# A second staging buffer for the weight loads of the second-half K and V sweeps

### What is the reference?

```python
def polymax(x):                     # in place of softmax
    # x > 0: x**2 + 1;  -100 <= x <= 0: 1 - 0.01 x;  all / 1000
    ...
qkv = layernorm(x) @ W_attn         # x: (4, 4096, 1024), W_attn: (1024, 3072)
q, k, v = jnp.split(qkv, 3, axis=-1)        # 16 heads of 64
att = jnp.einsum('bhid,bhjd->bhij', q, k) / 8
att = polymax(jnp.where(causal, att, -jnp.inf))
y = jnp.einsum('bhij,bhjd->bhid', att, v)
x = x + y.transpose(0, 2, 1, 3).reshape(B, T, C) @ W_proj
P = layernorm(x) @ U1               # rank 256
x = x + gelu(P @ V1 + b1) @ U2 @ V2 + b2
```

### What was edited?

`p4_sweep` gets a second staging tile at byte 20,480 of `poolD`. Tiles alternate between the two, and the load of tile `dc` waits for the cast of tile `dc - 2` instead of that of tile `dc - 1`. The loads of tiles 0 and 1 both wait for the VectorE work ahead of the sweep.

```diff
         def p4_sweep(colbase, is_v):
             entry_T = b.cnt["T"]
             casts = []
-            wstage4b = view(poolD, 16384, F32, [128, 1024])
+            stages4 = [view(poolD, 16384, F32, [128, 1024]),
+                       view(poolD, 20480, F32, [128, 1024])]
             for dc in range(DC):
-                b.wait("sync", "V", casts[-1] if casts else b.cnt["V"])
-                dd = b.dma(wstage4b[:, :],
+                b.wait("sync", "V", casts[dc - 2] if dc >= 2 else b.cnt["V"])
+                dd = b.dma(stages4[dc % 2][:, :],
                            W_attn[dc * 128:(dc + 1) * 128, colbase: colbase + 1024])
                 b.wait("vector", dd, 16)
                 b.wait("vector", "T", entry_T)
                 casts.append(b.op("vector", lambda e, o=wkvb[:, dc, :],
-                                  s=wstage4b[:, :]: e.tensor_copy(o, s), inc="V"))
+                                  s=stages4[dc % 2][:, :]: e.tensor_copy(o, s), inc="V"))
             wready = b.cnt["V"]
             b.wait("tensor", "V", wready)
```

### What does the profiler show before the change?

The page is one execution under the profiler, slowest core; times in us unless marked ns, Lnnn a source line. Parts: engine busy times, 40 slices in busy tenths (PEclk is TensorE's granted clock), DMA queues, the critical chain, the costliest instruction groups (busy, mean ns, idle before and its releaser), DMA issues.

```text
span 2111.7 us, 22621 instructions; the slowest of 8 cores (2095.7 to 2111.7 us)
## 1 busy us (share of the span) xinstructions
PE 1296.8 (61%) x6880; PEld 469.4 (22%) x6880; DVE 1256.7 (60%) x2171; ACT 760.6 (36%) x1074; POOL 0.2 (0%) x4
## 2 busy tenths in 40 slices
PE   3423286478667776767672927666775551468886
PEld 0001032243222221111110413322221220023332
DVE  4557433334899999999992323488997233344422
ACT  1100000001677777778770000176775000043333
POOL 0000000000000000000000000000000000000000
PEclk8655597799556667777785969855666785579898
DMA  5445201200000000000002020000001443001111
GB/s 164 159 120 198 80 20 60 79 1 1 1 1 1 1 1 1 1 1 1 1 1 80 8 73 1 1 1 1 1 1 31 155 151 102 0 0 41 40 41 40
DMA packets 37398, 87.68 MB, mean 42 GB/s; under 512 B 1953, under 2 KB 7330, under 8 KB 37282
## 3 DMA queue, kind: packets, MB, share of 16 engines
q1 hardware_dynamic: 30562, 75.75, 11.1%
q10 hardware_dynamic: 6720, 10.49, 1.6%
HBM read 77.85 MB, written 8.39 MB: 41 GB/s over the span
## 4 chain that ended last, share of the span: by engine, by line
PE 40%; DVE 28%; issue 16%; DMA 10%; ACT 4%; DVEq 1%; SPq 0%; ACTq 0%
DVE poolD L769 15%; DMA poolD<-W_attn 6%; PE ps L804 5%; PE ps L735 3%; PE ps L1135 3%; PE ps L940 3%; PE ps L925 3%; PE ps L636 3%; PE ps L1041 3%; PE ps L658 3%; PE ps L1155 3%; PE ps L616 3%; ACT poolD L756 2%; DVE poolD L782 2%; DMA poolD<-W_proj 2%
## 5 line engine op out<-in xcount | busy, mean ns | idle before, releaser
L756 ACT ACTIVATE poolD<-ps 128x1024 bf16<-128x1024 f32 (+3 forms) x640 | 560.8, 901 | 855.1 <-PE ps L735 671.1
L769 DVE SCALAR_TENSOR_TENSOR poolD<-poolD 128x1024 bf16<-128x1024 bf16 (+3 forms) x640 | 646.9, 1057 | 45.0 <-ACT poolD L756 23.3
L804 PE MATMUL ps<-poolD,poolA 128*64 128x512 bf16 (+3 forms) x1280 | 312.1, 472 | 227.4 <-DVE poolD L769 117.2
L735 PE MATMUL ps<-poolB,poolA 64*128 64x512 bf16 (+3 forms) x1280 | 286.5, 474 | 33.8 <-ACT poolD L761 16.4
L804 PEld LDWEIGHTS ps<-poolD,poolA 128*64 128x64 bf16 x1280 | 94.0, 119 | 420.2 <-issue 420.2
L1147 ACT ACTIVATE poolC<-ps,sb_b1s 128x512 bf16<-128x512 f32 x128 | 87.8, 687 | 120.1 <-PE ps L1135 72.8
L761 ACT ACTIVATE poolD<-ps,consts 128x256 bf16<-128x256 f32 x256 | 124.1, 485 | 0.0
L735 PEld LDWEIGHTS ps<-poolB,poolA 64*128 64x128 bf16 x1280 | 65.2, 102 | 239.3 <-issue 238.1
L812 PE MATMUL ps<-poolD,poolA 128*64 128x128 bf16 x512 | 86.7, 306 | 0.0
L1135 PE MATMUL ps<-poolC,poolB 128*128 128x512 bf16 x256 | 80.7, 401 | 5.2 <-DVE poolC L1120 1.5
L616 PE MATMUL ps<-poolC,poolD 128*128 128x512 bf16 x256 | 57.6, 389 | 42.0 <-DVE poolD L595 42.0
(11 more groups left out here) (100 smaller groups left out, 1145.6 us busy)
## 6 DMA issues: line engine op xcount, KB each, us to landing
poolD<-x_t SPq DMA_DIRECT2D x8, 2048.0 KB, 9.9
poolA<-x_t SPq DMA_DIRECT2D x8, 2048.0 KB, 9.8
poolD<-W_attn SPq DMA_DIRECT2D x12, 1024.0 KB, 5.0
poolD<-W_attn SPq DMA_DIRECT2D x16, 512.0 KB, 3.6
poolC<-x_own_t SPq DMA_DIRECT2D x8, 1024.0 KB, 6.0
y<-poolC SPq DMA_DIRECT2D x4, 2048.0 KB, 7.0
poolD<-W_proj SPq DMA_DIRECT2D x8, 512.0 KB, 3.8
poolD<-U ACTq DMA_DIRECT2D x5, 512.0 KB, 4.5
```

The source lines that it names most:

```text
L735: e.matmul(o, l, r, skip_group_check=True, start=True, stop=True, tile_position=tp),
L756: e.activation(o, i, AF.Relu), inc="S")
L769: e.scalar_tensor_tensor(o, i, 0.01, i, ALU.add, ALU.mult),
L804: e.matmul(o, l, r, skip_group_check=True, start=st, stop=True, tile_position=tp),
```

### What were the times without the change?

| what | value |
|---|---|
| timed runs | 2110.55 and 2153.04 us, median 2131.79 us |
| profiled execution, its own time | 2113.23 us |
| its span (slowest core, core 3) | 2111.7 us |
| the other cores' spans | 2095.7 to 2106.4 us |
| mean granted TensorE clock, core 3 | 0.724 of full speed |
| PE busy | 1296.8 us, 61% of the span |
| DVE (VectorE) busy | 1256.7 us, 60% |
| ACT (ScalarE) busy | 760.6 us, 36% |
| chain that ended last, DMA poolD<-W_attn | 6% of the span |
| issues poolD<-W_attn of 512 KB | 16, median 3.6 us from issue to landing |

### Faster or slower?

Run time went down by 1.1%.

The kernel after takes 2091.18 us (median of 14 runs) against 2113.84 us (13 runs of the kernel before, the two of the table above among them). The ratio is 0.9894, 95% interval 0.9864 to 0.9923, so it is faster by 22.4 us, with 16.3 to 28.7 us by the interval (0.0106, 0.0077 and 0.0136 of 2113.84).

A forecast was written before the change was run, and what follows sets the result against it. The prediction took the two load prologues, before the K and V sweeps, to bound the kernel, not an engine at work. The FFN stream's pace gave 25.9 us, raised to 27; 2113.2 - 27 gives 2086 us, range 2074 to 2106.

The forecast's parts named there:

- the prologues set the end: Before the K and V sweeps' first matmuls: TensorE's idle 37.5 and 36.9 us lies wholly on the path.
- The pace of a tile, 2.69 us: Weight loads of both sweeps: step falls from 4.54 us to the FFN stream's 2.69, saving 13.0 us a sweep.
- 27 us in place of 25.9: W_attn loads of both sweeps: at least as good as the FFN stream, so 27 us saved, not 25.9.
- Full overlap, a step of 2.27 us: Weight loads of both sweeps: halving the 4.54 us step would save 15.9 us a sweep, 31.8 us in both.
- The rival, a clock falling in the second attention half: Attention half after the sweeps: granted TensorE clock falls from 0.59 to 0.50, costing some 33 us, kernel near 2119 us.

### Why was the prediction right, and where it was a little off?

**The main cause.** The weights of each second-half sweep came in eight loads of 512 KB, each a round trip of about 3.65 us that waited for the cast of the tile before. The start of that chain in the kernel before, K sweep, core 3 (start, length, what):

```profile
1116.48 3.71 DMA poolD<-W_attn
...
1120.29 0.70 DVE poolD L912
...
1121.07 3.65 DMA poolD<-W_attn
```

In those 36 us TensorE and ScalarE did nothing, and VectorE only the eight casts, 5.55 us. With two staging buffers the chain of each sweep holds five loads instead of eight, and first issue to first matmul falls from 36.0 to 24.1 us. TensorE's waits ahead of the two sweeps fell by 23.5 us in the mean of the eight cores, and the kernel by 22.4 us (16.3 to 28.7). With the second buffer in the K sweep alone the kernel took 2098.73 us, ratio 0.9956, about half of the gain; with a third buffer and load 1 sent out together with load 0, three loads in each chain, it took 2072.32 us, ratio 0.9832, or 35.4 us of 2107.45, and the waits had fallen by 35.6 us.

**That the prologues set the end: right, to within 3.3 us.** The prediction took TensorE's idle time before the two sweeps as lying on the path in full. In three of the timed kernels the timed gain and the fall of the waits agree within 2 us: 22.4 and 23.5 us with the change, 25.7 and 27.5 us with load 1 sent out together with load 0, 35.4 and 35.6 us with three buffers. For the K sweep alone they are 9.3 us (6.1 to 12.4) and 12.6 us.

**The pace of a tile, 2.69 us: nearly right, with one step missing.** The prediction took the step of a tile with two buffers from a load stream that the kernel already had, that of the FFN weights, and by it saved 7 x (4.54 - 2.69) = 13.0 us a sweep; 11.9 us came. After the second cast the tiles do go at 2.51 us ((1138.10 - 1123.03) / 6). But the first step takes 4.52 us, because load 1 waits for cast 0: the count it waits for is read inside the loop, after cast 0 was added to it. The prediction counted seven overlapped steps, and six are. That step costs 1.8 us a sweep, and the faster pace of the six others gives 1.1 back. The last 0.3 us is in the step before: the 31.78 us from which 4.54 was taken hold the last issue's own 0.33 us, so the step was 4.49. With the count taken ahead of the loop, the prologue fell by another 2.4 to 2.7 us to 21.7 and 21.4 us, and the kernel took 2081.99 us, ratio 0.9878.

**27 us in place of 25.9, because the sweeps should do at least as well as the FFN stream: right in the pace, lost in the first step.** The rise of 1.1 us had no row behind it, but the pace bore it out, 2.51 against 2.69 us a tile. With load 1 sent out together with load 0, as the prediction had counted it, the waits fell by 27.5 us and the kernel by 25.7. With the change as it was made they fell by 23.5 and 22.4, and the predicted 2086 us is 5 us under the measured 2091.18, inside the range of 2074 to 2106. The FFN stream is also no exact twin: in the kernel before ScalarE's queue issues it, and from 1722 to 1768 us 4368 of its 5531 packets are under 2 KB, against 128 of 1153 in the K sweep. Whether that makes it slower no run shows.

**Full overlap, a step of 2.27 us: not reached, and rounds grow as they get fewer.** The prediction named it as the most that two buffers could give, 31.8 us for both sweeps. One load in flight lands in 3.65 us; in the kernel after the median of a load in the K sweep is 4.4 us, with three buffers 5.2 us. A round (prologue / loads in its chain) is 36.1 / 8 = 4.5 us before, 24.1 / 5 = 4.8 us after, 21.7 / 4 = 5.4 us with load 1 sent out together with load 0, 19.3 / 3 = 6.4 us with three buffers. So each round saved is paid back in part. An estimate from the rows fits a pair of loads: of 3.65 us, 1.31 us is the tile's own passage (the pace measured with all eight K loads in flight) and 2.3 us does not grow with size; a load sent 0.4 us behind another waits for most of the other's passage too, 3.65 + 1.31 - 0.4 = 4.6 us. The second load of the first pair, sent out together with load 0, took 4.63 us. The estimate does not carry over to three buffers: there the second load took 6.12 us in the K sweep and 5.78 us in the V sweep of core 3. What the other cores' loads add was not separated, and why rounds grow stays open to that extent.

**The rival, a clock falling in the second attention half: did not happen.** The prediction priced it at 33 us. The granted clock in 130 us of that half was 0.61 after and 0.59 before, and the half took 263.9 and 263.7 us on core 3.

### What carries over to other kernels?

Where a stage waits for all of a chain of loads, count the loads that follow each other in the chain of waits, and multiply by a whole round (here 4.5 us, of which the tile's own passage is 1.3 by the estimate above): a buffer is worth the rounds it takes away, less what the remaining ones grow by. Larger tiles in one buffer take rounds away as well: in the first-half projections of this kernel four serial loads of 1 MB took 25.9 us, where two buffers of 512 KB, in the same room, took 24.1 in the sweeps. Tiles of 1 MB were not tried in the sweeps themselves. After such a change look at the first two steps of the timeline, too: if the second load does not go out with the first, it may be waiting, as here, for a count that was taken too late.

### What did the runs show of the hardware that was not expected?

In a run with eight staging tiles in the K sweep, one queue, that of SyncE, carried eight loads of 512 KB in flight at 1.31 us each on core 3, 524,288 B / 1.31 us = 400 GB/s, and the issues cost 0.34 to 0.48 us each, 3.74 us from the first to the end of the last. Core 5 had the same eight loads in 1129.49 - 1118.02 = 11.47 us from first to last cast, 1.64 us a tile. Both cores from the DMA view of that run, K prologue, GB/s in 40 equal slices, first core 3 (1108 to 1124 us):

```profile
GB/s 0 0 0 0 20 133 92 236 369 440 410 420 399 410 420 420 420 410 451 410 420 410 410 420 420 410 420 399 348 420 379 369 143 82 0 0 0 0 0 0
```

and core 5 (1110 to 1130 us):

```profile
GB/s 0 0 0 0 0 0 0 0 0 0 41 131 287 401 361 238 254 279 344 369 287 311 328 344 311 336 320 197 188 311 352 393 401 426 434 410 262 90 0 0
```

Core 3 holds 399 to 451 GB/s in most slices; core 5 spends much of the stretch at 188 to 344 GB/s and ends at above 400. The Trainium skill, "HBM Reference", says that the two cores of a pair share their memory's bandwidth, about 358 GB/s each when both stream and about 425 GB/s for one alone. Core 3's rate is near the figure for one core alone; core 5's lower slices lie under the figure for two. The two traces would fit a core that streamed alone and one that shared part of the time; as each core's trace begins at its own zero, no run here shows which cores streamed at the same moment.
